# The head of a fused adaLN, attention and FFN kernel: weight loads, dummies and PSUM banks placed anew

**Profile.** The page is one execution under the profiler, slowest core; times in us unless marked ns, Lnnn a source line. Parts: engine busy times, 40 slices in busy tenths (PEclk is TensorE's granted clock), DMA queues, the critical chain, the costliest instruction groups (busy, mean ns, idle before and its releaser), DMA issues.

```text
span 427.3 us, 5315 instructions
## 1 busy us (share of the span) xinstructions
PE 418.1 (98%) x1930; PEld 344.5 (81%) x1930; DVE 390.0 (91%) x483; ACT 247.1 (58%) x369; POOL 15.7 (4%) x21
## 2 busy tenths in 40 slices
PE   7989999999999999999999999999999999999997
PEld 4777878888888888888888888888888888888885
DVE  2599999999999899999999998998999999978895
ACT  3577574556746694557634888267861846524440
POOL 6000000000010000100000100010000100100010
PEclk9799999999999999999999999999999999999999
DMA  5794000040003400204000340203004210210013
GB/s 144 209 364 158 32 0 2 0 151 3 0 2 49 154 2 0 38 13 155 2 0 1 55 149 2 72 26 51 0 2 147 29 23 0 23 28 0 2 14 85
DMA packets 18330, 23.35 MB, mean 55 GB/s; under 512 B 5616, under 2 KB 11296, under 8 KB 18304
## 3 DMA queue, kind: packets, MB, share of 16 engines
q1 hardware_dynamic: 15456, 17.98, 12.5%
q0 software_dynamic: 2144, 4.18, 6.4%
q10 hardware_dynamic: 704, 0.85, 0.7%
HBM read 14.68 MB, written 8.32 MB: 54 GB/s over the span
## 4 chain that ended last, share of the span: by engine, by line
PE 85%; DVE 0%; issue 0%; DVEq 0%
PE low_ps L453 15%; PE low_ps L454 15%; PE low_ps L455 15%; PE high_ps L453 13%; PE high_ps L454 13%; PE high_ps L455 13%; PE low_ps L473 2%; PE low_ps L637 1%; PE high_ps L637 1%; DVE y L1431 0%; DVEq L1430 0%; DVE phi L1259 0%
## 5 line engine op out<-in xcount | busy, mean ns | idle before, releaser
L893 ACT ACTIVATE silu<-low_ps 128x512 f32<-128x512 f32 x64 | 37.7, 595 | 29.4 <-PE low_ps L455 29.2
L453 PE MATMUL high_ps<-h_lo,up_hi 128*128 128x512 f32 x128 | 49.9, 390 | 0.6 <-DVE hid L1358 0.6
L453 PE MATMUL low_ps<-h_lo,gate_hi 128*128 128x512 f32 x128 | 50.4, 393 | 0.0
L454 PE MATMUL low_ps<-h_hi,gate_lo 128*128 128x512 f32 x128 | 49.8, 389 | 0.0
L455 PE MATMUL low_ps<-h_hi,gate_hi 128*128 128x512 f32 x128 | 49.8, 389 | 0.0
L454 PE MATMUL high_ps<-h_hi,up_lo 128*128 128x512 f32 x128 | 49.8, 389 | 0.0
L455 PE MATMUL high_ps<-h_hi,up_hi 128*128 128x512 f32 x128 | 49.8, 389 | 0.0
L1358 DVE TENSOR_TENSOR hid<-silu,high_ps 128x512 f32<-128x512 f32 x64 | 42.7, 678 | 3.3 <-PE high_ps L455 2.7
L453 PE MATMUL high_ps<-sparse,wd_hi 128*128 128x512 f32 x112 | 43.6, 389 | 0.0
L455 PE MATMUL high_ps<-sparse,wd_hi 128*128 128x512 f32 x112 | 43.6, 389 | 0.0
L454 PE MATMUL high_ps<-sparse,wd_lo 128*128 128x512 f32 x112 | 43.6, 389 | 0.0
(11 more groups left out here) (159 smaller groups left out, 890.7 us busy)
## 6 DMA issues: line engine op xcount, KB each, us to landing
xcol<-in_x_cols SPq DMA_DIRECT2D x8, 512.0 KB, 4.1
out_y<-x SPq DMA_DIRECT2D x7, 512.0 KB, 3.1
out_y<-y POOLq DMA_DIRECT2D x7, 512.0 KB, 6.0
xrow<-in_x_rows SPq DMA_DIRECT2D x6, 512.0 KB
hid<-in_w_gate SPq DMA_DIRECT2D x1, 1024.0 KB, 6.5
hid<-in_w_up SPq DMA_DIRECT2D x1, 1024.0 KB, 8.5
mag<-in_w_qkv ACTq DMA_DIRECT2D x1, 768.0 KB, 4.7
xrow<-in_x_rows SPq DMA_DIRECT2D x2, 256.0 KB, 5.1
```

What stands on the lines that cost most here:

```text
L453: nc.tensor.matmul(ps, w_hi, v_lo, start=start and n == 0, stop=False)
L454: nc.tensor.matmul(ps, w_lo, v_hi, start=False, stop=False)
L893: nc.scalar.activation(silu[:, b % 2], gate_ps[:, b % 2], ACT.Silu).then_inc(silu_made, 1)
```

**Starting point.**

| | us |
|---|---|
| time, median of 3 runs (lowest to highest) | 428.81 (428.41 to 429.39) |
| the profiled execution: time, span | 429.13, 427.3 |
| TensorE busy over the span | 418.1 (98%) |
| VectorE busy over the span | 390.0 (91%) |
| ScalarE busy over the span | 247.1 (58%) |
| TensorE busy from 80 to 427 us | 344.32 of 347.00 |
| TensorE busy from 60 to 80 us | 19.45 of 20.00 |

**Computes.**

```python
w = weights[conditions]                                # (128, 32, 32), gathered by index
c = einsum("bct,bcd->bdt", x, w)                       # the condition
q, k, v = split(c @ W_qkv.T);  q, k = phi(q), phi(k)   # phi(x) = elu(x) + 1
out = q * cumsum(k * v) / (q * cumsum(k) + 1e-9)       # over a sequence's 32 rows
x = x + out @ W_out.T * 16 ** -0.5
h = x @ W.T + scalings[a] * (x @ A[a].T) @ Bm[a].T     # a: the sequence's adapter
h = silu(h @ w_gate) * (h @ w_up)
x = x + top2of4(h) @ w_down
```

**Change tried.** The output and base adapter weights (`raw_wo`, `raw_wa`) are loaded after the first gathered group and divided right behind tile 0's condition. The four loads of the last group are issued by two queues. The index loads move to ScalarE's queue, the weight load of the projections is cut in two and comes behind them, and the adapter tables move to the sync queue with their mask later. Tile 1's row load is issued after the first store to `w_sel`. There are 27 dummies in place of 18, one more between groups 1 and 3, and three behind group 2, which is now the last; the second count of `cond_made` comes from the last dummy. Tile 2's condition goes to banks 2 and 3 and is made before tile 1's first projection. The second load of ScalarE's table is gone.

```diff
     BANK_FIRST = {"cond0": 0, "cond1": 1, "k0": 2, "v0": 3, "q0": 4, "k1": 5, "v1": 6, "q1": 7,
-                  "out0": 0, "out1": 1, "xa": 2, "ada0": 0, "ada1": 1}
-    BANK_AHEAD = {"cond0": 0, "cond1": 1, "k0": 2, "q0": 4, "k1": 5, "q1": 3, "v0": 6, "v1": 7,
+                  "out0": 2, "out1": 3, "xa": 2, "ada0": 0, "ada1": 1}
+    BANK_AHEAD = {"cond0": 0, "cond1": 1, "k0": 0, "q0": 4, "k1": 5, "q1": 1, "v0": 6, "v1": 7,
                   "out0": 0, "out1": 1, "xa": 1, "ada0": 0, "ada1": 1}
-    BANK_NEXT = {"cond0": 0, "cond1": 1, "k0": 4, "q0": 5, "k1": 3, "q1": 4, "v0": 0, "v1": 1,
+    BANK_NEXT = {"cond0": 2, "cond1": 3, "k0": 4, "q0": 5, "k1": 3, "q1": 4, "v0": 0, "v1": 1,
...
         SPLITS = [
-            (raw_qkv[:, 0], qkv_hi[:, 0], qkv_lo[:, 0], qkv_in, 16),
-            (raw_qkv[:, 1], qkv_hi[:, 1], qkv_lo[:, 1], qkv_in, 16),
+            (raw_qkv[:, 0], qkv_hi[:, 0], qkv_lo[:, 0], qkv_in[0], 16),
+            (raw_qkv[:, 1], qkv_hi[:, 1], qkv_lo[:, 1], qkv_in[1], 16),
             (raw_wo, wo_hi, wo_lo, wo_in, 16),
-            (raw_wa, wa_hi[:], wa_lo[:], wproj_in, 48),
-            (raw_la, la_hi[:], la_lo[:], wproj_in, 48),
-            (raw_lb, lb_hi[:], lb_lo[:], wproj_in, 48),
+            (raw_wa, wa_hi[:], wa_lo[:], wa_in, 16),
+            (raw_la, la_hi[:], la_lo[:], wproj_in, 32),
+            (raw_lb, lb_hi[:], lb_lo[:], wproj_in, 32),
...
+        def load_last_group(engine, part):
+            g = GRP - 1
+            engine.wait_ge(first_idx_in, 16)
+            for j in part:
+                own = slice(C * j, C * (j + 1))
+                at = engine.value_load(fidx[C * j:C * j + 1, g:g + 1], min_val=0, max_val=S - 1)
+                engine.dma_start(first_cond[own, g], cond_w[bass.ds(at, 1)].rearrange("s (c d) -> (s c) d", d=C)
+                                 ).then_inc(first_cond_in[g], 16)
...
                 if t > NEXT:
@@ -366,25 +367,25 @@
             sp.dma_start(fidx[:], first_idx).then_inc(first_idx_in, 16)
             load_first_xrow()
-            sp.dma_start(cidx[0:BPT, 0:1], cond_idx[BPT:2 * BPT]).then_inc(idx_in, 16)
-            sp.dma_start(cidx[0:REST, 1:2], cond_idx[2 * BPT:B]).then_inc(idx_in, 16)
-            load_last_group()
-
-            sp.wait_ge(first_cond_in[GRP - 2], 16)
-            load_xrow(1)
+            load_last_group(sp, range(BPG // 2))
+            sp.wait_ge(first_cond_in[0], 16)
             sp.dma_start(raw_wo, w_out.rearrange("(h p) n -> p h n", p=P)).then_inc(wo_in, 16)
+            sp.dma_start(raw_wa, w_ada.rearrange("(h p) n -> p h n", p=P)).then_inc(wa_in, 16)
             sp.wait_ge(gather_ahead_in, 16)
             sp.dma_start(w_sel[BPT:2 * BPT], gathered).then_inc(ahead_out, 16)
+            load_xrow(1)
             sp.wait_ge(gather_in, 16)
             sp.dma_start(w_sel[2 * BPT:B], gathered_rest).then_inc(gather_out, 16)
-            sp.dma_start(raw_wa, w_ada.rearrange("(h p) n -> p h n", p=P)).then_inc(wproj_in, 16)
             sp.wait_ge(ahead_out, 16)
             load_bdiag(1)
-            sp.dma_start(raw_la, lora_a.rearrange("(h p) n -> p h n", p=P)).then_inc(wproj_in, 16)
-            sp.dma_start(raw_lb, lora_b).then_inc(wproj_in, 16)
             load_xrow(2)
             sp.wait_ge(gather_out, 16)
             load_bdiag(2)
+            sp.dma_start(raw_la, lora_a.rearrange("(h p) n -> p h n", p=P)).then_inc(wproj_in, 16)
+            sp.dma_start(raw_lb, lora_b).then_inc(wproj_in, 16)
+            sp.dma_start(aidx[:], adapter_idx.to_broadcast([P, B])).then_inc(tables_in, 16)
+            sp.dma_start(lscale[:], lora_scale).then_inc(tables_in, 16)
+            sp.dma_start(lid[:], lora_id).then_inc(tables_in, 16)
             load_xcol(0)
             sp.dma_start(raw_gate, w_gate.rearrange("(h p) j q -> p h j q", p=P)).then_inc(gate_in, 16)
...
-            def keep_warm(ps, n, emptied=None):
+            def keep_warm(ps, n, last=None):
                 pe.wait_ge(idle_ready, 1)
-                if emptied is not None:
-                    pe.wait_ge(*emptied)
                 for _ in range(n):
-                    nc.tensor.matmul(ps, idle[:, 0:P], idle[:, GRP * C:], start=True, stop=True)
+                    dummy = nc.tensor.matmul(ps, idle[:, 0:P], idle[:, GRP * C:], start=True, stop=True)
+                if last is not None:
+                    dummy.then_inc(last, 1)
...
                 for h in range(KH):
-                    pe.wait_ge(*(freed(t - 1, f"cond{h}") if t <= NEXT else freed(t - 2, f"ada{h}")))
+                    pe.wait_ge(*(freed(0, f"cond{h}") if t == AHEAD else freed(0, "kv"[h] + "0") if t == NEXT
+                                 else freed(t - 2, f"ada{h}")))
...
-                if g == GRP // 2:
+                if g >= GRP // 2:
                     pe.wait_ge(*rows_in(0))
...
-                    if g == GRP - 1:
+                    if g == GRP // 2 and h == 0:
                         last.then_inc(cond_made, 1)
             BANK_BEFORE = {"k0": "cond0", "q0": "cond1", "k1": "k0", "q1": "q0", "v0": "k1", "v1": "q1"}
-            BANK_BEFORE_AHEAD = {"k0": "k0", "q0": "q0", "k1": "k1", "q1": "v0", "v0": "v1", "v1": "q1"}
-            BANK_BEFORE_NEXT = {"k0": (AHEAD, "q0"), "q0": (AHEAD, "k1"), "k1": (AHEAD, "q1"), "q1": (NEXT, "k0"),
+            BANK_BEFORE_AHEAD = {"k0": (AHEAD, "cond0"), "q0": (0, "q0"), "k1": (0, "k1"), "q1": (AHEAD, "cond1"),
+                                 "v0": (0, "v1"), "v1": (0, "q1")}
+            BANK_BEFORE_NEXT = {"k0": (AHEAD, "q0"), "q0": (AHEAD, "k1"), "k1": (0, "out1"), "q1": (NEXT, "k0"),
                                 "v0": (0, "ada0"), "v1": (0, "ada1")}
...
+                if is_first(t):
+                    pe.wait_ge(*freed(AHEAD, "q1"))
...
             def head():
-                keep_warm(warm_ps, 18)
+                keep_warm(warm_ps, 27)
                 first_cond_group(0)
                 first_cond_group(1)
+                keep_warm(warm_ps, 1)
+                first_cond_group(3)
                 first_cond_group(2)
-                first_cond_group(3)
+                keep_warm(warm_ps, 3, last=cond_made)
                 project(0, "k0")
                 project(0, "v0")
                 project(0, "q0")
@@ -771,9 +777,9 @@
                 project(0, "v1")
                 cond(1)
                 project(0, "q1")
+                cond(2)
                 project(1, "k0")
                 project(1, "q0")
-                cond(2)
                 project(1, "k1")
                 project(1, "q1")
...
-            act.dma_start(raw_qkv, w_qkv.rearrange("(h p) n -> p h n", p=P)).then_inc(qkv_in, 16)
+            act.dma_start(cidx[0:BPT, 0:1], cond_idx[BPT:2 * BPT]).then_inc(idx_in, 16)
+            act.dma_start(cidx[0:REST, 1:2], cond_idx[2 * BPT:B]).then_inc(idx_in, 16)
             exp_ln_set()
-            act.dma_start(aidx[:], adapter_idx.to_broadcast([P, B])).then_inc(tables_in, 16)
-            act.dma_start(lscale[:], lora_scale).then_inc(tables_in, 16)
-            act.dma_start(lid[:], lora_id).then_inc(tables_in, 16)
+            for k in range(KH):
+                act.dma_start(raw_qkv[:, k], w_qkv[P * k:P * (k + 1)]).then_inc(qkv_in[k], 16)
+            load_last_group(act, range(BPG // 2, BPG))
+
             def head():
                 split_weight(0)
                 split_weight(1)
                 cond_hi(0)
-                exp_ln_set()
+                split_weight(2)
+                split_weight(3)
                 phi_terms(0, 0)
                 phi_terms(0, 1)
                 phi_terms(0, 2)
-                split_weight(2)
                 cond_hi(1)
                 phi_terms(0, 3)
-                split_weight(3)
                 split_weight(4)
                 guess_inverse(0, 0)
                 guess_inverse(0, 1)
...
             def head():
                 idle_operand()
                 first_rows()
-                adapter_masks()
                 split_weight(0)
                 split_weight(1)
                 cond_lo(0, 0)
                 cond_lo(0, 1)
+                split_weight(2)
+                split_weight(3)
                 phi_sum(0, 0)
                 kv_product(0, 0)
                 k_scan(0, 0)
@@ -1688,10 +1695,10 @@
                 ratio(0, 0)
                 ratio(0, 1)
                 cond_lo(2)
+                adapter_masks()
                 attn_lo(0, 0)
                 attn_lo(0, 1)
                 phi_sums(1, 0)
-                split_weight(3)
                 k_scan(1, 0)
                 residual(0, 0)
```

More of the change, by code:

```diff
@@ L250, in adaln_attn_ffn @@
         tables_in = sem("tables_in")
-        qkv_in, wo_in, wproj_in, gate_in, up_in, wd_in = (
-            sem(f"{n}_in") for n in ("qkv", "wo", "wproj", "gate", "up", "wd"))
+        qkv_in = [sem(f"qkv_in{k}") for k in range(KH)]
+        wo_in, wa_in, wproj_in, gate_in, up_in, wd_in = (
+            sem(f"{n}_in") for n in ("wo", "wa", "wproj", "gate", "up", "wd"))
```

(3 more changed lines are left out.)

**Outcome.** About level: a run takes 0.35% less time than it did.

| | before | changed |
|---|---|---|
| time, median of 10 executions each, us | 429.26 (428.41 to 429.62) | 427.77 (426.38 to 428.85) |
| ratio | | 0.9965, 95% interval 0.9952 to 0.9977 |
| profiled execution: time, span, us | 429.13, 427.3 | 428.85, 427.0 |
| TensorE, VectorE busy, us | 418.1, 390.0 | 419.0, 390.7 |

The kernel became 1.49 us faster, half of the 3.0 us forecast. The ten executions spread over 2.5 us, and the profiled one is the slowest of them. With each execution come its span and its mean granted clock of TensorE, and these two go together. The table gives the number of executions in each class of clock (rounded: 0.999 stands under 1.000, 0.995 under 0.996, and so on) and their mean span; that of the kernel before is from 35 executions beside the first four experiments (17 more beside the last two gave none, 2, 12 and 3).

The account below looks back on a forecast made before the run. TensorE, almost always busy behind the first 60 us, passes on the head's saving; VectorE limits it to 2.9 us at the first output projection, a little over 3 with the second split: 428.8 - 3.0 = 425.8 us, between 424.6 and 428.2.

Parts of the forecast that it names:

- The clock: Tile 0's condition and first projections: added dummies keep TensorE's granted clock from falling to half, saving 2.4 us.
- The price of the dummies: Wait for the first gathered group: nine more dummies fill it, 0.16 us each if the clock has risen.
- the way to the slower side: Head: 27 dummies at 0.32 us end at 9.8 us, delay groups 1.5 us, clock falls: 430.0 us; slower 0.09.
- VectorE's part: First output projection: two splits shed (about 1.3 us), 0.41 us mask added, start 2 us earlier; gain limited to 2.9 us.
- From the head to the end: Behind the first 60 us TensorE is almost always busy, so the head's saving or loss reaches the end nearly whole.
- The gap at tile 1: Tile 1's first projection waits 1.53 us for VectorE; moving the 0.67 us split and tile 2's condition fill the gap.
- The rest without the clock: If the clock falls all the same, only the splits and the filled gap remain, about 1 us.
- The gathered blocks: Tile 1's gathered blocks must come about 2 us earlier; moving the 512 KB row load from before their store should suffice.

Follow-up runs that it names:

- the first four experiments: Changed kernel without new dummies, 429.25 us; kernel before with them alone, 428.33; changed kernel plus eleven at output projection, 427.29; that plus six in head, 427.53.
- the last two: Changed kernel with 31 dummies ahead, 5 behind groups, 11 at output projection, profiled again, 426.91 us; changed kernel with only the 27 ahead, 427.42 us.

**Why the prediction was half right.**

The 1.5 us come from nine more dummies (27 in place of 18), which fill TensorE's wait for the first gathered group. With the rest of the change kept and the dummies put back to 18, the kernel took 429.25 us, as much as before; with 27 ahead of the groups and no other new dummy, 427.42 us, as much as the whole change (427.77). They act through TensorE's granted clock, whose mean over an execution (1.000 is full speed) is recorded with each: with 18, all twelve executions had a mean clock of 0.992 or 0.988; with 27, four of twelve had 1.000, six 0.996 and two 0.992. What the dummies win reaches the end in full only with the rest of the change: dummies alone, with the old order of loads and splits, gave 428.33 us, about half of the gain. There TensorE still waited 0.83 us for VectorE at tile 1's first projection and 0.44 us ahead of tile 1's condition. Which part of the rest is needed was not separated.

The gain stopped at half of the 3.0 us forecast for two reasons. The clock stays up in only four of ten executions, and the mean span of the ten (425.6 us) is 1.1 us over that of these four. And the time of an execution beyond its profiled span grew by some 0.35 us in the mean, from 1.78 to 2.13 us, a term that the prediction did not have.

**The clock: this step failed.** The prediction said that the clock would stay up through tile 0's condition and the projections behind it, and priced this at 2.4 us as a thing that happens or not. It happens in some executions of the same program. Of ten executions of the changed kernel four had 1.000, with a mean span of 424.4 us: 2.9 us under the 427.3 us of most executions before, close to the forecast sum of 3.0 us. Four at 0.996 had 426.0 us and two at 0.992 had 427.0 us. The median is that of the mixture. In the one profile of the changed kernel, at 0.992, the clock was at half from about 11.3 to 14.7 us, under the first projections, where it was to stay up.

The Trainium skill, "TensorE: Matmul & The Clock Gate", Part 1 (section "What's actually happening"), calls the warm-up run-variable, and says that one kernel showed 6, 11 or 14 cold matmuls (at the low clock) depending on the phase at its start. Two profiles of one program here agree: its 31 dummies, which begin at half the pace, took 6.97 us in one and 7.44 us in the other. The mixture of the changed kernel, with spans from 423.9 to 427.0 us at clocks from 1.000 to 0.992, comes from falls behind the warm-up, and what decides on them in an execution is not shown.

**The price of the dummies was left out.** They were reckoned at 0.16 us each beyond the old ones, in time that was idle. But the train begins at half the pace, 0.32 us for a dummy, and the moment of the rise differs. With 31 ahead, five behind the groups and the later wait filled, no execution lost the clock, and the time was 427.53 us all the same, with a mean span 1.0 us over that of the changed kernel's executions at 1.000. The same kernel with six dummies less in the head (27 ahead, three behind the groups) had lost some clock in eight of twelve executions and was no slower: 425.3 us of mean span against 425.4. In the two profiles everything behind the longer train, to the first projection, comes 0.47 us later. How much of the 1.0 us is the train and how much the other dummies is not shown. This is a mild form of the way to the slower side that the prediction named (all 27 at half clock until 9.8 us); its full form was seen in no profile.

**VectorE's part: right in its kind, too large in size.** The step said that VectorE starts some 2 us earlier with the clock and sheds enough work to bring the output projection 2.9 us forward, which is then the limit of the gain there. From its first product with a value projection to the low halves of the output projection VectorE took 17.12 us before (17.22 to 34.34), 16.39 us after (16.63 to 33.02) and 16.40 us in an execution with more dummies and the clock up (15.66 to 32.06). So the chain is 0.7 us shorter, and its start moved by 0.6 us with the fall and by 1.6 us without it: 1.3 us and 2.3 us at the output projection, not 2.9. The sum counted two splits (1.3 us) ahead of this point, but in the kernel before only one lay there; the other came behind the low halves at 34.34 us:

```profile
36.68 0.68 DVE L1235 TENSOR_TENSOR wa_lo<-mag,wa_hi 128x512 fp32r<-128x512 f32 x1
```

**From the head to the end: right.** The prediction said that what the head saves reaches the end nearly whole. In the profile with the clock up throughout, the output projection starts 2.3 us sooner than before (32.84 against 35.13 us) and the span is 2.8 us shorter (424.5 against 427.3).

**The gap at tile 1: right, but a new wait took its place.** The 1.53 us wait ahead of tile 1's first projection is gone, and tile 2's condition is already made there. TensorE then came to the output projection sooner than VectorE and waited 1.80 us for it (before: 0.32). In the profiled execution the clock fell to 0.50 behind this wait, from 35.2 to 38.5 us; the nine matmuls or so in it took 0.43 us each instead of 0.23. With this wait filled by dummies no execution was at 0.992 any more (two of ten before that), and the time was 427.29 us: worth 0.3 us of mean span (425.3 against 425.6), not clear of the spread. That the wait brings the fall is not shown: in two profiles of kernels that differ in the head's dummies alone, TensorE waited 1.78 us at the same place, and the clock stayed at 1.00 behind it.

The section "HAM oscillation — how this bites in real kernels" of that page of the Trainium skill, "TensorE: Matmul & The Clock Gate", describes waits of TensorE after which the next block of matmuls starts cold. The traces here agree in part at most: behind the 1.80 us of wait the block started at full clock and half clock came 1.4 us later, and behind the two waits of 1.78 us it did not come.

**The rest without the clock: right in size at equal clock, but not in the median.** The prediction gave about 1 us to the splits and the filled gap. At equal clock it is 0.9 us of span (426.4 against 427.3 us at 0.992). In the median of the kernel without the new dummies it did not show: the clock was lower more often (five of twelve executions at 0.988, against seven of 35 before), which left 0.5 us of mean span, and 0.3 us of this went in time outside the span. Whether the change brings the lower clock is not shown. In its one profile the 18 dummies happened to take 5.00 us instead of 5.73, and TensorE's wait for the first group was 2.22 us instead of 1.34.

**The gathered blocks: right.** The first read of tile 1's blocks is issued at 14.55 us instead of 16.95, and tile 1's condition follows the projection before it without a wait, at 20.08 us instead of 21.07. With the old loads and the new dummies TensorE waited 0.44 us there and began it at 20.88 us.

**What to carry to other kernels.**

A fall of the clock that comes in some executions of a program and not in others is to be forecast as shares of executions with a price for each, not as kept or lost: list the clock and the span of every execution before believing one profile. Dummies ahead of late data cost time of their own when the clock rises late, so the number that always keeps the clock need not be the best: 31 ahead kept it in twelve of twelve executions and gave 427.53 us, 27 in four and gave 427.29. And whoever removes a wait of the busiest engine should look at the next place where that engine meets the engine behind it: here 1.53 us of wait went at tile 1's first projection and 1.80 us came at the output projection some nine microseconds behind it.

**What was not expected of the hardware.**

The view of the granted clock says 1.00 from the start, but the dummies' pace does not: in the changed kernel three of 384 columns began in half a microsecond up to 4.5 us, and five after it. In the kernel before eighteen of them took 5.73 us, 0.32 us each, to the end of the train. Of the clock's two levels, 0.32 us for 384 columns is the pace of 1.2 GHz and 0.16 us that of 2.4 GHz, so the train begins at half clock whatever the view says. A clock of 1.000 over an execution thus does not count the slow start, and executions of that class still differ by how long it lasted.

```profile
1.20:4.00 2.80, 2.79 (x9) 1.33 (x10) 0.16 (x1) 1.28 (x1) 1.31 (x3) 1.00 0.48 131
4.00:4.50 0.50, 0.50 (x3) 0.27 (x2) 0.00 (x0) 0.00 (x0) 0.43 (x1) 1.00 1.15 246
4.50:5.00 0.50, 0.50 (x5) 0.30 (x4) 0.00 (x0) 0.00 (x0) 0.27 (x1) 1.00 0.92 328
```

(Windows view of the changed kernel; the second column of numbers is TensorE with its count.)

The time of an execution is longer than its span. The difference was 1.7 to 1.9 us in all 35 executions of the kernel before, and in all twelve with the dummies alone; with the changed loads and order it was 2.3 to 2.5 us in five of ten executions of the changed kernel, and 2.2 to 2.5 us in five to eight of twelve in the others. This costs some 0.35 us of the changed kernel's mean time, comes with the change of loads and order and not with the dummies, and lies outside what the trace shows. Its cause stays open.
